# Means of three contexts by column sums and an adding product, a later wait of VectorE, an earlier table load

## The chip, the cores and the metric

The kernel runs on one core of a Trainium2 chip. Times are device microseconds of one execution. Three timed runs of the kernel before gave a median of 3357.83 us (3356.09 to 3358.71). The profile and the trace are of one further execution.

## The reference, cut to what matters

Input x is 4 batches of 512 tokens with 512 channels. Three recurrent layers (layer norm, token shift, mixing by small weights, a recurrence of 32 heads, a feed part) are followed by an attention layer over a context of 1024 positions per batch. The attention normalizes each context position over its 512 channels before keys and values are made:

```python
mu = jnp.mean(x, axis=-1, keepdims=True)
var = jnp.mean(jnp.square(x - mu), axis=-1, keepdims=True)
return (x - mu) * jax.lax.rsqrt(var + LN_EPS) * gamma + beta
...
a = _layer_norm(audio_kv, ln_gamma, ln_beta)
Q = (hidden_states @ Wq.T)...; K = (a @ Wk.T)...; V = (a @ Wv.T)...
attn = jax.nn.softmax(scores, axis=-1)
return hidden_states + jnp.tanh(gate) * out
```

The mean over channels is what the change computes in another way, for the contexts of batches 1 to 3.

## The kernel before, in words

All is held with channels on the 128 partitions: the 512 channels are four blocks (k = 0 to 3) of 128. The order of every engine's work is written out by hand, and the engines meet by semaphores. PSUM tiles are handed out in rings: each ring owns some banks, and a tile takes the bank of the tile as many places before it in the ring, so it waits until that one has been emptied.

**The start.** SyncE issues the load of x's first unit, then five small loads (parameters, edges, first states, the attention's norm parameters, the gate; one semaphore, start_loaded), then the first layer's small weights. GpSimd and VectorE build constants (ones, identity, pick, fold, pick4), counted by const_ready; TensorE, ScalarE and SyncE wait until all CONSTS of them are there. The first layer norm then goes from engine to engine: column sums of x on TensorE (L614), a copy on ScalarE (L1079), the product with pick4 that adds the four blocks (L637), the subtraction on VectorE (L1473), the square on ScalarE (L1082), sums (L620), square root (L1084), reciprocal (L1476), spread (L626), product with x (L1479), then the affine on ScalarE (L1088), the shift (L1493) and the mixture (L1484) on VectorE. ScalarE waits for start_loaded ahead of the affine (L1316), VectorE already ahead of all its work (L1464). ScalarE clears v_m, rz and one column of d_in behind the affine; its tables are loaded where a function first needs another set.

**The attention.** The work is 256 turns, 64 per batch. In turn n TensorE makes the scores of head n (L894); every fourth turn it also multiplies the last block of four heads with the values (L913, L922); then it transposes the probabilities of turn n-3 (L904), in two halves, one into a bank of t_ring that ScalarE empties (L1279), one into a bank of d_ring that VectorE empties (L1742). VectorE takes the maximum of the scores (L1737), ScalarE the exponential (L1286). Scores have two slots, so the scores of turn n wait for the exponential of turn n-2. Keys, queries, values, outputs and the next batch's norm stand beside these turns: BESIDE says in which turn TensorE makes each tile, and it does so at the end of the turn. VectorE and ScalarE take such a tile at the start of their next turn. d_ring has two banks, shared by the blocks' outputs, the transposes' second halves and all tiles beside.

The norm of the next context stands there as mean0 and mean1 (turn 42), var (46), rstd0 and rstd1 (50). A mean is four products of 128x512 with ones, one per block, added up in one bank (L853). Because every entry of ones is 1/512, each partition of the bank holds the mean. VectorE subtracts it (`centred`, L1696), ScalarE squares both halves behind the exponential of its turn (`square`, L1249), and TensorE sums the squares with 32-column weights, one group of 32 output partitions per quarter (L837). SyncE loads the context (L495) once the last keys of the batch before are made (turn 34); TensorE waits for it ahead of mean0.

Of the kernel before, what the change touches and what calls it, by code (L numbers as in the profile page):

```python
# [10 lines left out]
ACT = mybir.ActivationFunctionType  # L11
AX_X = mybir.AxisListType.X

P = 128
# [3 lines left out]
KT = E // P  # L18
# [32 lines left out]
AD = E // AH  # L51
# [16 lines left out]

BESIDE = {0: [(0, "v5")], 1: [(0, "v6")], 2: [(0, "v7")], 4: [(0, "k10")], 6: [(0, "k11")], 8: [(0, "q1")], 10: [(-1, "wo0")], 14: [(-1, "wo1")],
# [3 lines left out]
FIRST = ["mean0", "mean1", "var", "q0", "rstd0", "rstd1", "k00", "k01"] + [f"v{n}" for n in range(5)]  # L73
PARTS = ["q0", "k00", "k01"] + [f"{w}{e}{n}" for e in range(1, KT) for w, n in (("k", 0), ("k", 1), ("q", ""))]
# [17 lines left out]

def other_tiles():
    def of(b, name):
        return [] if name == "var" else [(b, name, "act" if name[0] == "v" else "dve")]

    tiles = []
    for name in FIRST:
        tiles += of(0, name)
    for n in range(HEADS + LAG + 1):  # L100
        tiles += [(n // HPT - 1, "out", "dve")] if n % HPT == HPT - 1 and n >= HPT else []
        tiles += [(n - LAG, "t", "dve")] if 0 <= n - LAG < HEADS else []
        for b, name in beside(n):
            tiles += of(b, name)
    return tiles + [(B - 1, f"wo{m}", "dve") for m in range(KT)]
# [26 lines left out]
F_ACT = ["kk0", "kk1"]  # L132
OUT_PE = ["b00", "b01", "b10", "b20", "b21", "b30"]

CONSTS = 10


def laid_out():
# [111 lines left out]
def build(nc, a):  # L250
    ctx = ExitStack()
    with ctx:
        def sb(name, shape, dt=F32):
            return ctx.enter_context(nc.sbuf_tensor(name, shape, dt))
# [6 lines left out]
        ones = sb("ones", [P, P])  # L261
        pick = sb("pick", [P, B, P])
        fold = sb("fold", [P, DM])
        eps = sb("eps", [P, 1])

        lnp = sb("lnp", [P, 2 * KT])
# [12 lines left out]
        def view(name, pattern=None, **dims):  # L279
            at, size = AT_AT[name]  # L280
            after = at - SIDE_AT - SIDE_COLS
            v = rest[:, after:after + size] if after >= 0 else mem[:, at:at + size]
            return v.rearrange(pattern, **dims) if pattern else v
# [19 lines left out]
        xl, lm, sxa = unit("xl"), unit("lm"), unit("sxa")  # L303
# [19 lines left out]
        d_in = part_of("d_in", "p (k j c) -> p k j c", k=2, c=ROW)  # L323
# [18 lines left out]
        const_ready = sem("const_ready")  # L342
        zeroed = sem("zeroed")
        start_loaded = sem("start_loaded")
# [88 lines left out]

        def squares(b, sh):
            return ay if sh == 0 else ao[b % 2]

        def part(name, n):

# [158 lines left out]
        def _(pe):  # L597
# [230 lines left out]
            def batch_tile(b, name):  # L828

                if name == "var":  # L830
                    t = opened(t_ring, b, name)
                    for sh in range(2):
                        pe.wait_ge(ln_act.sem, ln_act.at(b, f"sq{sh}"))
                    for k in range(KT):
                        for c in range(4):
                            src = squares(b, c // 2)[:, k, SQ * (c % 2):SQ * (c % 2) + SQ]
                            last = mm(t[AD * c:AD * c + AD, 0:SQ], ones[:, 0:AD], src, start=k == 0, stop=k == KT - 1, skip_group_check=True)  # L837
                    t_ring.fill(last, b, name)
                    return
                t = opened(d_ring, b, name)  # L840
                if (b, name) == (0, "mean0"):

                    pe.wait_ge(*a_ring.empty_at(ITS - 1, "g1"))
                    pe.wait_ge(*a_ring.empty_at(ITS - 1, "w2g1"))
                if b == 0 and name in ("k00", "q0", "v0", "wo0"):
                    of = "w" + name[0] if name[0] != "w" else "wo"
                    pe.wait_ge(at_loaded[of], 16)
                if name[:4] == "mean":
                    sh = int(name[4])
                    if sh == 0:  # L850
                        pe.wait_ge(cx_loaded, 16 * (b + 1))
                    for k in range(KT):
                        last = mm(t, ones[:], an[:, k, 512 * sh:512 * sh + 512], start=k == 0, stop=k == KT - 1)  # L853
                elif name[:4] == "rstd":
                    sh = int(name[4])
                    pe.wait_ge(ln_dve.sem, ln_dve.at(b, "rc"))
                    for o in range(2):
                        last = mm(t[:, SQ * o:SQ * o + SQ], pick[:, 2 * sh + o, :], astd, start=True, stop=True, skip_group_check=True)
                elif name[0] == "k":
                    e, sh = int(name[1]), int(name[2])  # L860
                    if e == 0:
                        pe.wait_ge(ln_act.sem, ln_act.at(b, f"an{sh}"))
                    for k in range(KT):
                        last = mm(t, wk[:, k, P * e:P * e + P], an[:, k, 512 * sh:512 * sh + 512], start=k == 0, stop=k == KT - 1)  # L864
                elif name[0] == "q":
                    e = int(name[1])
                    if e == 0:
                        pe.wait_ge(xq_loaded, 16 * CHUNKS * (b + 1))
                    for k in range(KT):
                        last = mm(t, wq[:, k, P * e:P * e + P], xq[:, k, :], start=k == 0, stop=k == KT - 1)  # L870
                elif name[0] == "v":
                    st = int(name[1])
                    for k in range(KT):
                        last = mm(t, an[:, k, P * st:P * st + P], wv[:, k, :], start=k == 0, stop=k == KT - 1)  # L874
                else:
                    m = int(name[2])
                    pe.wait_ge(*d_ring.empty_at(KT * TT * b + KT * TT - 1, "out"))
                    for k in range(KT):
                        last = mm(t, wo[:, k, P * m:P * m + P], ao[b % 2][:, k, :], start=k == 0, stop=k == KT - 1)  # L879
                d_ring.fill(last, b, name)  # L880
# [187 lines left out]
        def _(act):  # L1068
            f = nc.scalar.activation
            act.wait_ge(const_ready, CONSTS)  # L1070

            def filled(tiles, it, name):
                act.wait_ge(tiles.full, tiles.full_at(it, name))
                return tiles.bank(it, name)
# [164 lines left out]
                    act.wait_ge(*c_ring.empty_at(it, f"fk{n}"))  # L1239
                    f_act.inc(f(part_of("sxc")[:, cols], part_of("sxc")[:, cols], ACT.Square), it, f"kk{n}")  # L1240

            def square(b, sh):
                act.wait_ge(*d_ring.empty_at(b, f"mean{sh}"))
                if b and sh == 0:

                    act.wait_ge(out_stored, 16 * KT * (b - 1))
                    if b >= 2:
                        act.wait_ge(d_ring.full, d_ring.full_at(b - 2, f"wo{KT - 1}"))
                ln_act.inc(f(squares(b, sh), an[:, :, 512 * sh:512 * sh + 512], ACT.Square), b, f"sq{sh}")  # L1249

            def deviation(b):
                t_ring.empty(f(astd, filled(t_ring, b, "var")[:, 0:SQ], ACT.Sqrt, bias=eps[:]), b, "var")
# [42 lines left out]
            def after(b, name):  # L1295
                if name[0] in "kq":
                    first_part(b, name)
                elif name == "var":
                    deviation(b)
                elif name[0] == "v":  # L1300
                    values_of(b, int(name[1]))

# [20 lines left out]
            f(gate[:, 1:2], gate[:, 0:1], ACT.Tanh).then_inc(gate_ready, 1)  # L1323
            cleared(part_of("v_m"))
            cleared(part_of("rz"))
            f(d_in[:, :, :, 0:1], ones[:, 0:64].rearrange("p (k j o) -> p k j o", k=2, o=1), ACT.Copy, scale=0.0).then_inc(zeroed, 1)
            for s in range(-1, ITS + 2):
                e, c, b, n = s - 2, s - 1, s, s + 1
                has_e, has_c, has_b, has_n = 0 <= e < ITS, 0 <= c < ITS, 0 <= b < ITS, n < ITS
# [124 lines left out]
        def _(dve):  # L1454
# [6 lines left out]
            nc.vector.tensor_reduce(fold[:], ident[:].rearrange("p (b h) -> p h b", b=B), AX_X, ALU.add).then_inc(const_ready, 1)  # L1461
            dve.wait_ge(const_ready, 9)
            nc.vector.tensor_copy(pick4, fold[:, 0:1].broadcast_to((P, P))).then_inc(const_ready, 1)
            dve.wait_ge(start_loaded, 16 * 5)  # L1464

            def filled(tiles, it, name):
                dve.wait_ge(tiles.full, tiles.full_at(it, name))
                return tiles.bank(it, name)
# [18 lines left out]
            def norm_a(it, which):  # L1487
                layer = layer_of(it)
                if which in ("m1", "rc", "xn"):
                    norm(it, which, a_ring, a_dve, a_act, xl, xl, std_a)  # L1490
                if which == "sx":
                    dve.wait_ge(a_act.sem, a_act.at(it, "pad"))
                    a_dve.inc(tt(sxa, xa_a[:, :, 0:TC], xa_a[:, :, PAD:PAD + TC], ALU.subtract), it, "sx")  # L1493
                if which == "lm":
                    dve.wait_ge(a_dve.sem, a_dve.at(it, "sx"))
                    a_dve.inc(mixture(lm, sxa, xa_a, lambda k: par(layer, MAAX, k)), it, "lm")
# [267 lines left out]
                elif name[:2] == "wo":  # L1764
                    gated_out(b, int(name[2]))

            for n in ("m1", "rc", "xn", "sx", "lm"):
                norm_a(0, n)
            for s in range(-1, ITS + 2):
                e, c, b, n = s - 2, s - 1, s, s + 1  # L1770
# [231 lines left out]
```

## Time and profile before

| | |
|---|---|
| median of three timed runs | 3357.83 us |
| the profiled execution | 3359.69 us, of which the span in the trace is 3358.0 us |
| TensorE, matmuls | 3205.9 us busy, 95% of the span |
| VectorE | 2628.4 us, 78% |
| ScalarE | 1884.6 us, 56% |
| mean granted clock of TensorE | 0.987 of full |

Matmuls are pipelined, and their ends are modelled, so the busy share of TensorE is an upper figure. More is to be had from the chain of work that ended last, and from the timeline: it lists an engine's instructions with their start and length, and, in brackets, the idle time ahead of one and what ended it. On TensorE a matmul in fp32 is two instructions. Neighbouring rows of one engine overlap by about 0.1 us.

### The profile page before, as it was taken

Reading aid. Unit: us, or ns where it says so; the run is one execution under the profiler, and the core shown is the slowest. Engines: PE = TensorE matmul, PEld = TensorE weight load, DVE = VectorE, ACT = ScalarE, POOL = GpSimd, SP = SyncE. Lnnn points to the kernel's source line nnn. Section 1 sums busy time; section 2 is a strip of 40 time slices with the busy share of each in tenths; the row PEclk is TensorE's granted clock in tenths of the full one; section 3 lists DMA queues with packets and bytes.
Section 4 is the critical chain, followed back from the end, with each engine's and each line's share of the span. In section 5 each row is a group of like instructions: output and inputs, shape, how many; then the busy total and the mean of one; then the engine's idle time right before and its main releaser. Section 6 shows DMA issues by size and latency. Waiting matters only on the chain.

```text
span 3358.0 us, 77396 instructions
## 1 busy us (share of the span) xinstructions
PE 3205.9 (95%) x33056; PEld 2390.2 (71%) x33056; DVE 2628.4 (78%) x3721; ACT 1884.6 (56%) x3113; POOL 226.0 (7%) x457
## 2 busy tenths in 40 slices
PE   6889999999999999999999999998999999998998
PEld 4667777777777777777777777776566666665666
DVE  2888888989888888888888898987447567566566
ACT  2556555565565555555555555554346656556555
POOL 0000000000000000000000000000101010010110
PEclk8889999999999999999999999999999999999999
DMA  3113322333333223333332233324324234133221
GB/s 117 60 70 114 114 101 98 121 139 106 110 114 114 103 97 123 121 117 114 114 114 101 98 119 125 103 106 159 107 57 116 51 75 111 32 89 103 62 68 48
DMA packets 91924, 336.82 MB, mean 100 GB/s; under 512 B 16704, under 2 KB 37824, under 8 KB 65600
## 3 DMA queue, kind: packets, MB, share of 16 engines
q0 software_dynamic: 39936, 234.91, 21.6%
q1 hardware_dynamic: 51216, 93.68, 8.7%
q8 instruction: 265, 4.34, 0.5%
q10 hardware_dynamic: 432, 3.28, 0.2%
q14 instruction: 75, 0.61, 0.1%
HBM read 252.11 MB, written 16.78 MB: 80 GB/s over the span
## 4 chain that ended last, share of the span: by engine, by line
PE 73%; DVE 21%; ACT 3%; issue 1%; DMA 1%; SPq 0%; DVEq 0%; ACTq 0%
PE psum L729 31%; DVE rw L1647 6%; PE psum L738 6%; PE psum L904 5%; PE psum L922 3%; DVE rw L1630 3%; PE psum L874 3%; PE psum L864 3%; PE psum L779 3%; PE psum L894 3%; DVE rw L1529 2%; DVE psum L1737 2%; PE psum L879 2%; DVE rw L1535 2%; PE psum L682 2%; PE psum L803 1%
## 5 line engine op out<-in xcount | busy, mean ns | idle before, releaser
L729 PE MATMUL psum<-rw 128*128 128x256 f32 x6144 | 1412.7, 385 | 10.3 <-DVE rw L1535 4.9
L729 PEld LDWEIGHTS psum<-rw 128*128 128x128 f32 x6144 | 1150.8, 191 | 214.1 <-issue 42.6
L1647 DVE TENSOR_TENSOR rw<-rw 128x2048 f32<-128x2048 f32 x192 | 432.8, 2286 | 33.4 <-PE psum L803 30.3
L1737 DVE CUSTOM_DVE_ANT_0 psum<-psum,mem 128x1024 f32<-128x1024 f32 x256 | 313.4, 1224 | 81.1 <-PE psum L894 80.9
L1286 ACT ACTIVATE rest<-psum,mem 128x1024 f32<-128x1024 f32 x256 | 284.9, 1113 | 80.1 <-DVE mem L1737 78.4
L1195 ACT ACTIVATE rw<-psum 128x512 f32<-128x512 f32 x192 | 199.3, 1150 | 128.8 <-PE psum L779 128.8
L904 PE MATMUL psum<-ident,rest 128*128 128x128 f32 x2048 | 269.4, 275 | 0.2 <-ACT mem L1279 0.2
L904 PEld LDWEIGHTS psum<-ident,rest 128*128 128x128 f32 x2048 | 235.0, 141 | 38.5 <-issue 13.1
L1529 DVE SCALAR_TENSOR_TENSOR rw<-psum,rw 128x256 f32<-128x256 f32 x480 | 196.1, 475 | 83.4 <-PE psum L695 43.5
L1921 POOL DMA_DIRECT2D rw<-big_dram x192 | 101.2, 528 | 2309.6 <-PE psum L729 2275.7
L894 PE MATMUL psum<-side 128*128 128x512 f32 x512 | 211.8, 495 | 23.0 <-ACT rest L1286 20.7
L738 PE MATMUL psum<-rw 128*128 128x512 f32 x432 | 221.5, 632 | 12.7 <-ACT rw L1157 7.9
L1279 ACT ACTIVATE mem<-psum 128x512 f32<-128x512 f32 x256 | 151.9, 594 | 144.6 <-PE psum L904 144.6
L1630 DVE TENSOR_TENSOR_SCAN rw<-rw 128x2112 f32<-128x2112 f32 x48 | 218.3, 4549 | 7.4 <-ACT rw L1195 7.4
L1088 ACT ACTIVATE rw<-rw 128x256 f32<-128x256 f32 x192 | 99.8, 590 | 215.1 <-DVE rw L1479 215.1
L1742 DVE COPY mem<-psum 128x512 f32<-128x512 f32 x256 | 175.7, 686 | 37.1 <-PE psum L904 37.1
L803 PE MATMUL psum<-rw 128*32 128x128 f32 x6144 | 196.6, 278 | 4.6 <-DVE rw L1647 4.6
L1212 ACT ACTIVATE rw<-rw 128x1024 f32<-128x1024 f32 x96 | 190.3, 2035 | 0.0
L803 PEld LDWEIGHTS psum<-rw 128*32 128x32 f32 x6144 | 163.0, 111 | 37.7 <-issue 25.2
L1617 DVE TENSOR_TENSOR rw<-psum,rw 128x512 f32<-128x512 f32 x168 | 113.5, 688 | 91.6 <-PE psum L738 89.2
L1936 POOL DMA_DIRECT2D side<-mem x256 | 123.3, 490 | 738.2 <-DVE mem L1713 622.0
L738 PEld LDWEIGHTS psum<-rw 128*128 128x128 f32 x432 | 74.3, 194 | 107.5 <-issue 82.1
(153 smaller groups left out, 4421.3 us busy)
## 6 DMA issues: line engine op xcount, KB each, us to landing
rw<-big_dram POOLq DMA_DIRECT2D x192, 1024.0 KB, 5.2
side<-mem POOLq DMA_DIRECT2D x256, 128.0 KB, 4.3
rw<-xs_dram SPq DMA_DIRECT2D x32, 512.0 KB, 3.5
side<-mem SPq DMA_DIRECT2D x256, 64.0 KB, 2.1
rw<-rw SPq DMA_DIRECT2D x192, 64.0 KB, 1.9
xs_dram<-rw SPq DMA_DIRECT2D x24, 512.0 KB, 5.3
rw<-x_dram SPq DMA_DIRECT2D x16, 512.0 KB, 3.6
mem<-xs_dram SPq DMA_DIRECT2D x16, 512.0 KB, 4.4
```

Of the source, the lines that this page charges most:

```text
L729: last = mm(t[:, o * TC:(o + 1) * TC], big[:, k, P * m:P * m + P], src[:, k, 0:TC], start=k == 0, stop=k == KT - 1, skip_group_check=True)
L738: b_ring.fill(mm(t, blk, src, start=True, stop=True), it, name)
L803: last = mm(t[32 * q:32 * q + 32, o, s, :], rz[:, k, c, 32 * m:32 * m + 32], s_bd[:, half, NM * i + m, :], start=False, stop=c == 3, skip_ ...
L894: last = mm(t[:, sh, :], q_side[group % 2][:, h, P * q:P * q + P].bitcast(F32R), k_side[group % 2][:, h, sh * 512:sh * 512 + 512].bitcast( ...
L904: last = nc.tensor.transpose(tokens(t, o), tokens(probs[:, n % HPT, :], first + o), ident[:])
L1195: b_ring.empty(f(to, t, ACT.Copy), it, f"U{pair}{q}")
L1212: state_act.inc(f(to, s_in[:, k % 2, :, 0:NC], ACT.Copy), it, f"t{k}")
L1286: s_ring.empty(f(probs[:, n % HPT, :].rearrange("p (a s) -> p a s", a=2), s_ring.bank(n, "s"), ACT.Exp, scale=-1.0, bias=mx[:, n % 8:n % 8 ...
L1529: last = stt(to[:, m, :], t[:, o * TC:(o + 1) * TC], par(layer, MAAS, KT * FAN[s] + m), sxa[:, m, :], ALU.add, ALU.mult)
L1630: state_dve.inc(nc.vector.tensor_tensor_scan(s_flat, d_flat, s_flat, 0.0, ALU.mult, ALU.add), it, f"scan{pair}")
L1647: state_dve.inc(tt(s_bd[:, half, :, :].rearrange("p c (h j) -> p c h j", h=4), own, place, ALU.mult), it, f"b{k}{half}")
L1737: maxima.inc(nc.vector.tensor_tensor_reduce(t, t, mbias.rearrange("p (a s) -> p a s", a=2), 1.0, 3.4e38, ALU.add, ALU.min, accum_out=mx[:, ...
```

## The change

Three things change.

1. For batches 1 to 3, two tiles sum0 and sum1 are added to the d_ring in turn 39, and mean0 and mean1 move from turn 42 to 41. A sum tile has the four blocks' column sums side by side: block k's sums of 512 positions stand on the partitions 32k to 32k+31. ScalarE copies it to SBUF, into the buffer of the second square. A mean tile is then one product of that copy with add4, a constant that picks the rows 0, 32, 64 and 96. Batch 0 keeps its way.
2. VectorE's wait for start_loaded moves from ahead of its work to behind the first three steps of the first norm (m1, rc, xn).
3. ScalarE's clearing of d_in's column moves to the front of its program, where it waits for the constants only.

The constant add4 is one more copy on VectorE, so CONSTS is 11.

```diff
-          42: [(1, "mean0"), (1, "mean1")], 46: [(1, "var")], ...
+          39: [(1, "sum0"), (1, "sum1")], 41: [(1, "mean0"), (1, "mean1")], 46: [(1, "var")], ...
...
-        return [] if name == "var" else [(b, name, "act" if name[0] == "v" else "dve")]
+        return [] if name == "var" else [(b, name, "act" if name[0] == "v" or name[:3] == "sum" else "dve")]
...
-CONSTS = 10
+CONSTS = 11
...
+        def sums(b):
+            return view(f"ao{b % 2}")
...
-                if name[:4] == "mean":
+                if name[:3] == "sum":
+                    sh = int(name[3])
+                    if sh == 0:
+                        pe.wait_ge(cx_loaded, 16 * (b + 1))
+                    for k in range(KT):
+                        last = mm(t[AD * k:AD * k + AD, :], ones[:, 0:AD], an[:, k, 512 * sh:512 * sh + 512], start=True, stop=True, skip_group_check=True)
+                elif name[:4] == "mean" and b:
+                    sh = int(name[4])
+                    pe.wait_ge(*d_ring.empty_at(b, f"sum{sh}"))
+                    last = mm(t, add4[:], sums(b)[:, 512 * sh:512 * sh + 512], start=True, stop=True)
+                elif name[:4] == "mean":
...
             act.wait_ge(const_ready, CONSTS)
+            f(d_in[:, :, :, 0:1], ones[:, 0:64].rearrange("p (k j o) -> p k j o", k=2, o=1), ACT.Copy, scale=0.0).then_inc(zeroed, 1)
...
-            def square(b, sh):
-                act.wait_ge(*d_ring.empty_at(b, f"mean{sh}"))
-                if b and sh == 0:
+            def summed(b, sh):
+                if sh == 0:
                     act.wait_ge(out_stored, 16 * KT * (b - 1))
                     if b >= 2:
                         act.wait_ge(d_ring.full, d_ring.full_at(b - 2, f"wo{KT - 1}"))
+                t = filled(d_ring, b, f"sum{sh}")
+                d_ring.empty(f(sums(b)[:, 512 * sh:512 * sh + 512], t, ACT.Copy), b, f"sum{sh}")
+
+            def square(b, sh):
+                act.wait_ge(*d_ring.empty_at(b, f"mean{sh}"))
+                if b and sh == 0:
+                    act.wait_ge(out_stored, 16 * KT * (b - 1))
...
             cleared(part_of("rz"))
-            f(d_in[:, :, :, 0:1], ones[:, 0:64].rearrange("p (k j o) -> p k j o", k=2, o=1), ACT.Copy, scale=0.0).then_inc(zeroed, 1)
...
-            dve.wait_ge(start_loaded, 16 * 5)
+            nc.vector.tensor_copy(add4[:], fold[:, 0:1].broadcast_to((P, P))).then_inc(const_ready, 1)
...
-            for n in ("m1", "rc", "xn", "sx", "lm"):
+            for n in ("m1", "rc", "xn"):
+                norm_a(0, n)
+            dve.wait_ge(start_loaded, 16 * 5)
+            for n in ("sx", "lm"):
                 norm_a(0, n)
```

## Rows read from the trace of the kernel before

**Rows 1.** The page: shares of the chain that ended last, by engine.

```profile
PE 73%; DVE 21%; ACT 3%; issue 1%; DMA 1%; SPq 0%; DVEq 0%; ACTq 0%
```

**Rows 2.** Timeline, first 25 us: start, length (us), engine, line, operation, idle before.

```profile
3.26 0.23 DVE L1463 COPY rw<-fold 128x128 f32<-128x128 f32 x1
3.62 0.43 SPq L457 DMA_DIRECT2D rw<-small_dram  x1
...
4.40 1.08 PE L614 MATMUL psum<-rw,ones 128*32 128x256 f32 x8 [4.40 <-DMA rw<-x_dram]
5.59 1.28 ACT L1079 ACT_TABLE_LOAD   x1 [5.59 <-PE psum L614]
6.88 0.38 ACT L1079 ACTIVATE rw<-psum 128x256 f32<-128x256 f32 x1
...
7.32 1.22 PE L637 MATMUL psum<-rw 128*128 128x256 f32 x2 [1.84 <-ACT rw L1079]
14.14 1.22 DVE L1473 TENSOR_TENSOR rw<-rw,psum 128x1024 f32<-128x1024 f32 x1 [10.65 <-DMA gate<-gate_dram]
...
21.18 2.07 ACT L1088 ACTIVATE rw<-rw 128x256 f32<-128x256 f32 x4 [3.11 <-DVE rw L1479]
```

**Rows 3.** The chain in order of time, 2450 to 3250 us: start, length.

```profile
3050.18 6.87 PE psum L853 x16
```

**Rows 4.** Timeline of TensorE, turn 46 of context 1, turns 40 to 46 of context 3.

```profile
2600.93 1.22 PE L894 MATMUL psum<-side 128*128 128x512 f32 x2 [3.58 <-ACT rest L1286]
...
2603.79 2.19 PE L837 MATMUL psum<-mem,ones 128*32 128x256 f32 x32
...
3045.11 0.71 PE L894 MATMUL psum<-side 128*128 128x512 f32 x2
...
3057.35 0.27 PE L913 MATMUL psum<-ident,mem 128*128 128x128 f32 x1
...
3059.43 1.10 PE L904 MATMUL psum<-ident,rest 128*128 128x128 f32 x8
3060.29 0.71 PE L894 MATMUL psum<-side 128*128 128x512 f32 x2
...
3067.06 0.73 PE L894 MATMUL psum<-side 128*128 128x512 f32 x2 [3.58 <-ACT rest L1286]
...
3068.59 1.93 PE L837 MATMUL psum<-mem,ones 128*32 128x256 f32 x32
```

**Rows 5.** Timeline of ScalarE, turns 39 to 44 of context 3.

```profile
3044.95 0.60 ACT L1279 ACTIVATE mem<-psum 128x512 f32<-128x512 f32 x1 [2.19 <-PE psum L904]
3045.45 1.11 ACT L1286 ACTIVATE rest<-psum,mem 128x1024 f32<-128x1024 f32 x1
...
3061.71 3.71 ACT L1249 ACTIVATE mem<-mem 128x2048 f32<-128x2048 f32 x2
```

**Rows 6.** DMA issues: count, KB each, median us to landing; first 30 us, whole span.

```profile
rw<-small_dram SPq DMA_DIRECT2D x1, 1216.0 KB, 14.1
...
mem<-ctx_dram SPq DMA_DIRECT2D x3, 2048.0 KB, 11.0
```

**Rows 7.** Stretches: us, busy us of each engine (instructions), granted clock, DMA share, GB/s.

```profile
30.00:40.00 10.00, 5.39 (x35) 2.43 (x34) 4.62 (x12) 1.47 (x5) 0.00 (x0) 0.71 0.01 2
...
2602.00:2604.00 2.00, 2.00 (x13) 1.66 (x15) 1.39 (x3) 1.42 (x4) 0.00 (x0) 0.50 0.03 8
```

**Rows 8.** Timeline of SyncE, context 3.

```profile
3030.18 0.34 SPq L495 DMA_DIRECT2D mem<-ctx_dram  x1
```

**Rows 9.** Timeline of VectorE, turns 40 to 43 of context 3.

```profile
3046.00 1.22 DVE L1737 CUSTOM_DVE_ANT_0 psum<-psum,mem 128x1024 f32<-128x1024 f32 x1
...
3047.14 0.68 DVE L1742 COPY mem<-psum 128x512 f32<-128x512 f32 x1
3047.74 1.22 DVE L1737 CUSTOM_DVE_ANT_0 psum<-psum,mem 128x1024 f32<-128x1024 f32 x1
...
3057.08 2.29 DVE L1696 TENSOR_TENSOR mem<-mem,psum 128x2048 f32<-128x2048 f32 x1 [1.15 <-PE psum L853]
```

More of the change, by code:

```diff
@@ L263, in build @@
         fold = sb("fold", [P, DM])
+        add4 = sb("add4", [P, P])
         eps = sb("eps", [P, 1])
@@ L1240, in feed @@
                     f_act.inc(f(part_of("sxc")[:, cols], part_of("sxc")[:, cols], ACT.Square), it, f"kk{n}")
+            def summed(b, sh):
+                if sh == 0:
+                    act.wait_ge(out_stored, 16 * KT * (b - 1))
+                    if b >= 2:
+                        act.wait_ge(d_ring.full, d_ring.full_at(b - 2, f"wo{KT - 1}"))
+                t = filled(d_ring, b, f"sum{sh}")
+                d_ring.empty(f(sums(b)[:, 512 * sh:512 * sh + 512], t, ACT.Copy), b, f"sum{sh}")
             def square(b, sh):
@@ L1246, in square @@
                     act.wait_ge(out_stored, 16 * KT * (b - 1))
-                    if b >= 2:
-                        act.wait_ge(d_ring.full, d_ring.full_at(b - 2, f"wo{KT - 1}"))
                 ln_act.inc(f(squares(b, sh), an[:, :, 512 * sh:512 * sh + 512], ACT.Square), b, f"sq{sh}")
@@ L1299, in after @@
                     deviation(b)
+                elif name[:3] == "sum":
+                    summed(b, int(name[3]))
                 elif name[0] == "v":
```

2 rows, old and new, of the table BESIDE are left out of this document.

## The prediction

> **What bounds the kernel now.** I read the page first. In the chain of work that ended last [rows 1] TensorE holds nearly three quarters and VectorE a fifth, so a change pays where it shortens TensorE's stream or a stretch in which TensorE stands idle. The change touches two such places, each read in the timeline. The first is the start [rows 2]: VectorE's first subtraction waits for the gate's load until 14.14, although its product was done at 7.32 + 1.22 = 8.54. Nothing else runs meanwhile, so this is a pure stall of the whole core. The second is the means of contexts 1 to 3 [rows 3]: 16 matmul instructions that the chain counts at 6.87 us, three times. The attention's cadence there is not TensorE's alone: right behind the means TensorE waits 3.58 us for ScalarE's exponential, which stands in ScalarE's queue behind two squares of 3.71 us together [rows 4, 5]. So a shorter mean helps only as far as the two other engines follow.
>
> **The start.** Three edits act here.
>
> *The table load.* ScalarE's first instruction is now the clearing of d_in, which waits for the constants alone. These are ready at 3.26 + 0.23 = 3.49; the added copy for add4 has the form of that row, so it costs at most another 0.23 and takes them to 3.7 [rows 2]. The load of 1.28 us then runs from 3.7 to 5.0, and the clearing of 64 elements, which I put at no more than L1079's 0.38, to 5.4. The first sums fill at 4.40 + 1.08 = 5.48, so the copy starts at about 5.6 instead of 6.88: 1.28 us earlier. The later constants cost TensorE nothing, as its first matmul waits for x until 4.40, 0.7 us after 3.7. If that cover were gone the cost would be 0.23 at most. The clearing leaves its old place behind the affine, where ScalarE's next step is one that TensorE has to feed first; I count nothing for it.
>
> The rows show the copy starting right behind its table load, 5.59 + 1.28 = 6.87 [rows 2]. The Trainium skill, page "ScalarE: Activation LUTs", section "What ACT_TABLE_LOAD costs", adds a drain of about 1.38 us to a load of 1.283 us. By that, an estimate, the copy would come 2.66 us earlier; the next load would cap the start's gain at 7.04 us (below), and the sum would be 0.2 us lower. The row shows no such drain, and I go by the row.
>
> *The waits.* The product then runs from about 6.04 to 7.26, and VectorE's first subtraction can begin at 14.14 - 6.84 = 7.30, as it no longer waits for the five small loads. Behind it hang the square, the variance sums, the square root, the reciprocal, the spread and the product with x, which end at 21.18 where ScalarE starts the affine: 21.18 - 14.14 = 7.04 us, all of it work in series. This chain now ends at 21.18 - 6.84 = 14.34. What is late next: ScalarE's affine waits for the same five loads, and the last of them, the gate, is what ended VectorE's wait at 14.14 [rows 2]. That is 0.2 us before 14.34, so the gain stays **6.84 us**. If the gate landed later, both kernels would shift and the gain would grow to 7.04 at most; 1 us earlier leaves it at 5.8. Next is the small weights' load, landed at 3.62 + 14.1 = 17.7 [rows 2, 6]. It is wanted behind the affine (14.34 + 2.07 = 16.4), the shift and the mixture, each at least as long as the subtraction of the same size, 1.22: not before 18.8. It does not bind. The wait put in front of VectorE's shift has only its own stream behind it, and that needs the affine anyway, so it costs nothing.
>
> From the affine on the program is unchanged until context 1, and the later loads are triggered by the engines' own progress, so the 6.84 us stays to the end. An edge of the range: TensorE's granted clock lies between its levels in the early stretches [rows 7], so a shift may move a rise. The three timed runs spread over 2.6 us, and I take 1.5 us either way.
>
> **The means.** Per context (three of them):
>
> *TensorE.* 8 matmuls of 128x512 go, 6.87 us, 0.86 each [rows 3]. In come eight of 128*32 (four column groups at a time) and two of 0.86. The variance row has the sums' form: 32 instructions of 256 columns in 1.93 us, the same columns as 16 of 512 [rows 4]. So the sums cost 1.93, 0.96 each. Bounds: 1.72, if four groups cost just what one matmul does (2 x 0.86), and 6.87, if they run one after another; I take the variance row, which is the nearest. TensorE's work falls from 6.87 to 1.93 + 1.72 = 3.65, by 3.2 us.
>
> By the page "TensorE: Matmul & The Clock Gate" of the Trainium skill, section "Measured speedup vs the span model", packing pays less than its factor: 3.07 times for four row tiles, 2.38 for three column tiles. By 3.07, an estimate, the sums would take 6.87/3.07 = 2.24 us, and the time would rise by 3 x 0.3 = 0.9 us if all of it counted. The variance row shows 3.56 times, and I keep it.
>
> *ScalarE* gets two copies of 128x512 out of PSUM, 0.5 us each to the next instruction (L1279's, 0.59 long) [rows 5].
>
> *The context.* It is wanted three turns earlier. It is issued at 3030.18 and lands about 11.0 us later, at 3041.2; sum0 starts at 3045.11 [rows 4, 6, 8]. 3.9 us remain, so it costs nothing; above a landing of 14.9 us each us is one of waiting.
>
> *The order.* I replay turns 39 to 46 of context 3 from these durations, zero being 3045.11. TensorE: scores 0.56 (0.71 long, less what overlaps the next), transposes 0.85 (3059.43 to 3060.29), weighted block with its small transpose 2.1 (3057.35 to 3059.43) [rows 4]. VectorE: maximum 1.14 (3046.00 to 3047.14; some 0.15 more until ScalarE has it), copy 0.6 (3047.14 to 3047.74), centring 2.2 (2.29 long) [rows 9]. ScalarE: copy 0.5 (3044.95 to 3045.45), exponential 1.1, squares 3.7 [rows 5].
> Sum0 runs 0 to 0.96, sum1 1.0 to 1.96, turn 40's scores and transposes to 3.4, turn 41's to 4.8, mean0 to 5.6. Mean1 needs the bank of turn 38's transposes, which VectorE frees only at 6.3, so it ends at 7.2. The centrings run at 6.6 to 8.8 and 8.8 to 11.0. Turn 42's transposes need the bank of mean0, so they end at 9.3; turn 43's scores end at 9.9. Its weighted block needs turn 39's copy, which stands in VectorE's queue behind both centrings and maximum 42: 12.8. It ends at 14.7, turn 40's transposes at 15.6, turn 44's scores at 16.1. Turn 41's transposes need the bank that ScalarE frees with the copy of the inverse sums, behind exponential 42 (12.3 to 13.4) and the squares (to 17.1): they start at 17.4. Turn 45's scores wait for exponential 43 until 19.1, turn 46's for exponential 44 until 20.8. In the trace they start at 3067.06 - 3045.11 = 21.95. So of 3.2 us saved **1.2 us** arrive: the centrings and the squares, which keep their length, take the rest as waits (0.6 for mean1, 0.6, 2.8, 1.3, 0.9). Behind it comes the variance, where TensorE bounds again and VectorE is a little behind as before; I let 1.2 stand. Three contexts: 3.6 us. Bounds: 9.7 (all of 3 x 3.2) and, if two more contexts meet the slow clock told of below and nothing else is won, a loss of some 3.
>
> **Sum.** The profiled execution has 3359.69 us (span 3358.0, 1.7 around it), 1.86 above the median of the runs. 3359.69 - 6.84 - 3.6 = 3349.25 for it; off the median, 3357.83 - 10.4 = **3347.4 us**.
>
> **Rivals.**
> *All of TensorE's saving counts.* For: TensorE has by far the largest share of the chain [rows 1]. Against: the 3.58 us of waiting for ScalarE right behind the means [rows 4]. 3357.83 - 6.84 - 9.66 = 3341.3.
> *The attention gives nothing, the start alone does.* For: the replay ends with waits, and one slip of an engine takes 1.2 us. The clock may fall as well: behind such a wait in context 1 the granted clock was at 0.50 for 2 us, the lower level of 1.2 GHz, and from turn 46's scores to the end of the variance it took 5.05 us there (2600.93 to 2603.79 + 2.19) against 3.46 in context 3 [rows 4, 7]. Twice 1.6 us more would take nearly all of the 3.6 away: 3350.6 to 3351.0.
> *The start gives nothing.* For: ScalarE still waits for the same gate load. Against: that wait comes 7.04 us of series work later. 3357.83 - 3.6 = 3354.2.
> *Slower: the column groups run one after another.* Place: the sums; price 6.87 - 1.93 = 4.94 us per context, on TensorE's path: 3347.4 + 14.8 = 3362.2. It is slower than before from sums of 1.93 + 10.4/3 = 5.4 us on. Against it: the variance, of the same form, at over three times that speed [rows 4].
>
> **How the numbers follow.** Chances: forecast 0.56, all of TensorE's saving 0.14, attention nothing 0.16, start nothing 0.07, slower 0.07 (a late context and like waits counted with it). The range reaches from the second case with a little clock, 3341.0, to above the third, 3353.0; left out are the last two. About 0.2%, 6.7 us, is what a measurement here can tell from no change. Faster than 3351.1: most of the forecast (0.52), all of the second, half of the third: 0.74. Slower than 3364.5: 0.03. Between: 0.23.
>
> **What would show it.** VectorE's first subtraction at about 7.3 us and the affine at 14.3; a wait of the affine for the gate would prove that step short. ScalarE's first table load ahead of the first sums. Sums of about 1.9 us per context, context loads landed before them, and turn 46's scores some 20.8 us after turn 39's transposes, with the longest wait of TensorE at turn 43's weighted block. The forecast is wrong if the contexts gain over 2.5 us or under 0.3 each, or if the early clock loses more than 2 us.

## The result, and the profile after

| | before | changed kernel |
|---|---|---|
| median of eight timed runs | 3361.02 us (3356.09 to 3368.65) | 3351.16 us (3348.01 to 3353.55) |
| the profiled execution | 3359.69 us | 3352.87 us |
| its span | 3358.0 us | 3351.1 us |

The ratio is 0.9966, with a 95% interval of 0.9954 to 0.9979: of 3361.02 us that is 11.4 us less than before (7.1 to 15.5; the two medians lie 9.9 us apart), where the sum gave 10.4. The time lies in the range. The runs of before came out higher than the three that were known ahead (3361.02 against 3357.83), which is most of the distance between 3347.4 and 3351.16.

The two profiled executions differ by 6.8 us only. That is 3.6 us less than the sum for this pair; most of it is the clock of one execution against that of another, as is told further down.

The start of the changed kernel, in the same view as [rows 2]:

```profile
0.81 1.28 ACT L1086 ACT_TABLE_LOAD   x1 [0.81 <-PEq L2020]
...
3.40 0.29 DVE L1488 COPY add<-fold 128x128 f32<-128x128 f32 x1
...
3.73 0.31 ACT L1086 ACTIVATE rw<-ones 128x64 f32<-128x64 f32 x1 [1.63 <-DVE add L1488]
...
4.60 1.08 PE L618 MATMUL psum<-rw,ones 128*32 128x256 f32 x8 [4.60 <-DMA rw<-x_dram]
5.74 0.38 ACT L1095 ACTIVATE rw<-psum 128x256 f32<-128x256 f32 x1 [1.70 <-PE psum L618]
...
7.44 1.22 DVE L1497 TENSOR_TENSOR rw<-rw,psum 128x1024 f32<-128x1024 f32 x1 [3.74 <-PE psum L641]
...
14.83 2.08 ACT L1104 ACTIVATE rw<-rw 128x256 f32<-128x256 f32 x4 [3.46 <-DMA gate<-gate_dram]
```

VectorE's first subtraction begins at 7.44 instead of 14.14, and what it waits for is the product. The affine (last row) begins at 14.83 instead of 21.18, 6.35 us earlier, and this time it is the gate's load that ends its wait: ScalarE idles 3.46 us ahead of it, against 3.11 in [rows 2] where the product ended the wait, so the gate costs 0.35 us.

TensorE around the means of context 3, in the view of [rows 4]; turn 39's transposes end at 3036.78 + 0.85 = 3037.63:

```profile
3036.78 1.09 PE L918 MATMUL psum<-ident,rest 128*128 128x128 f32 x8
3037.81 1.92 PE L857 MATMUL psum<-mem,ones 128*32 128x512 f32 x16
...
3042.44 1.02 PE L861 MATMUL psum<-mem,add 128*128 128x512 f32 x2
3044.06 1.13 PE L861 MATMUL psum<-mem,add 128*128 128x512 f32 x2 [0.60 <-DVE mem L1766]
...
3046.61 0.66 PE L918 MATMUL psum<-ident,rest 128*128 128x128 f32 x4 [0.52 <-DVE mem L1720]
...
3050.64 1.96 PE L936 MATMUL psum<-mem 128*32 128x128 f32 x64 [2.80 <-DVE mem L1766]
...
3055.10 1.06 PE L918 MATMUL psum<-ident,rest 128*128 128x128 f32 x8 [1.01 <-ACT mem L1316]
3056.59 0.73 PE L908 MATMUL psum<-side 128*128 128x512 f32 x2 [0.43 <-ACT rest L1309]
...
3058.36 0.73 PE L908 MATMUL psum<-side 128*128 128x512 f32 x2 [0.17 <-ACT rest L1309]
3059.90 1.93 PE L841 MATMUL psum<-mem,ones 128*32 128x256 f32 x32
```

The two sums take 1.92 us, a mean's two instructions 1.0 to 1.1 by their length. In place of the one wait of 3.58 us in [rows 4] there are six, and the longest, 2.80 us, stands ahead of turn 43's weighted block and is ended by VectorE's copy of turn 39 (L1766). The scores of turn 46 begin at 3058.36 - 3037.63 = 20.73 us after turn 39's transposes. In the kernel before it was 21.95.

What holds them, on VectorE and ScalarE, in the views of [rows 9] and [rows 5]:

```profile
3044.27 4.48 DVE L1720 TENSOR_TENSOR mem<-mem,psum 128x2048 f32<-128x2048 f32 x2
3048.66 1.23 DVE L1761 CUSTOM_DVE_ANT_0 psum<-psum,mem 128x1024 f32<-128x1024 f32 x1
...
3049.81 0.69 DVE L1766 COPY mem<-psum 128x512 f32<-128x512 f32 x1
```

```profile
3049.98 1.11 ACT L1309 ACTIVATE rest<-psum,mem 128x1024 f32<-128x1024 f32 x1 [3.26 <-DVE mem L1761]
...
3051.09 3.70 ACT L1272 ACTIVATE mem<-mem 128x2048 f32<-128x2048 f32 x2
3054.69 0.26 ACT L1316 ACTIVATE mem<-psum 128x128 f32<-128x128 f32 x1
```

Both centrings run back to back (4.48 us), then maximum 42, then the copy that TensorE waits for. ScalarE waits 3.26 us for the same maximum, and then runs the squares for 3.70 us ahead of the small copy (L1316) that frees TensorE's next bank.

The granted clock (second last but two) in stretches of 4 us of the changed kernel, as in [rows 7]:

```profile
2584.00:2588.00 4.00, 2.45 (x48) 2.48 (x52) 2.60 (x5) 3.10 (x4) 0.00 (x0) 0.57 0.74 250
...
2628.00:2632.00 4.00, 3.58 (x5) 1.65 (x6) 2.10 (x4) 1.32 (x3) 0.00 (x0) 0.62 0.00 0
2820.00:2824.00 4.00, 4.00 (x61) 3.62 (x54) 0.71 (x3) 4.00 (x5) 0.00 (x0) 0.57 0.29 95
3092.00:3096.00 4.00, 3.60 (x5) 1.50 (x6) 2.09 (x4) 1.31 (x3) 0.00 (x0) 0.64 0.00 0
```

It fell towards the lower level (1.2 GHz, 0.50) four times in the contexts, each time behind a wait of TensorE. The profile of before shows one such fall, in context 1.

### The profile page after: what moved, and what is told of

Its sections match the earlier page's. It is cut to its first block, busy times and chain, and to the rows that moved or that the text cites. A ratio compares the mean times of both kernels' runs of the same rounds, so it can differ in the third digit from the quotient of the medians.

```text
span 3351.1 us, 77435 instructions
## 1 busy us (share of the span) xinstructions
PE 3201.9 (96%) x33068; PEld 2386.8 (71%) x33068; DVE 2629.2 (78%) x3722; ACT 1888.0 (56%) x3119; POOL 226.1 (7%) x457
## 4 chain that ended last, share of the span: by engine, by line
PE 73%; DVE 22%; ACT 2%; issue 2%; DMA 1%; SPq 0%; DVEq 0%; ACTq 0%
PE psum L733 31%; PE psum L742 6%; DVE rw L1671 6%; PE psum L918 5%; PE psum L936 4%; DVE rw L1654 3%; PE psum L888 3%; PE psum L878 3%; PE psum L783 3%; PE psum L908 2%; DVE rw L1553 2%; DVE psum L1761 2%; PE psum L893 2%; DVE rw L1559 2%; PE psum L807 2%
## 5 line engine op out<-in xcount | busy, mean ns | idle before, releaser
L1302 ACT ACTIVATE mem<-psum 128x512 f32<-128x512 f32 x256 | 151.8, 594 | 141.9 <-PE psum L918 141.9
L1766 DVE COPY mem<-psum 128x512 f32<-128x512 f32 x256 | 175.8, 687 | 37.7 <-PE psum L918 37.7
```

## The experiments

Ratios are against runs of the kernel before on the same chip, with a 95% interval. "The distance" is that from the end of turn 39's transposes to the scores of turn 46, read from TensorE's timeline in contexts 1 to 3. "The stretch" is the time from that end in context 1 to the end of the execution, so it holds all that the new means can change.

**The table load alone (e4_table).**

```diff
             act.wait_ge(const_ready, CONSTS)
+            f(d_in[:, :, :, 0:1], ones..., ACT.Copy, scale=0.0).then_inc(zeroed, 1)
...
-            f(d_in[:, :, :, 0:1], ones..., ACT.Copy, scale=0.0).then_inc(zeroed, 1)
```

> The kernel before with the clearing of d_in and its table load alone moved to the front. My theory: the first copy 1.28 us earlier, but the first subtraction still at 14.1 us, where the gate's load ends VectorE's wait: 0 us less. Rival (the table load is on the path by itself): 1.28 us less, first subtraction before 13.5.

Measured: ratio 1.0004 (0.9995 to 1.0013). The first copy and the first subtraction in its timeline:

```profile
5.69 0.38 ACT L1080 ACTIVATE rw<-psum 128x256 f32<-128x256 f32 x1 [1.86 <-PE psum L614]
...
15.62 1.22 DVE L1473 TENSOR_TENSOR rw<-rw,psum 128x1024 f32<-128x1024 f32 x1 [12.13 <-DMA gate<-gate_dram]
```

The copy comes 1.2 us earlier and nothing follows from it: VectorE waits 12.13 us for the gate. That load landed at 15.6 here, at 14.1 in the profile of before and at 13.8 in e2_means.

**VectorE's wait alone (e3_wait).**

```diff
-            dve.wait_ge(start_loaded, 16 * 5)
...
-            for n in ("m1", "rc", "xn", "sx", "lm"):
+            for n in ("m1", "rc", "xn"):
+                norm_a(0, n)
+            dve.wait_ge(start_loaded, 16 * 5)
+            for n in ("sx", "lm"):
```

> The kernel before with VectorE's wait alone moved; the table load stays ahead of the first copy. My theory: the first subtraction at 8.6 us, the affine 7.04 us later at 15.6, so the gate's load (landed at 14.1 to 14.9) is no longer what it waits for; 5.5 us less than before. Rival (the gate's load sets the affine in any case): the affine at 14.1 to 14.9 us, as in the kernel with both edits.

Measured: ratio 0.9977 (0.9966 to 0.9988). The subtraction begins at 8.71, and the affine 7.05 us later, behind the product:

```profile
8.71 1.22 DVE L1472 TENSOR_TENSOR rw<-rw,psum 128x1024 f32<-128x1024 f32 x1 [5.23 <-PE psum L637]
...
15.76 2.07 ACT L1088 ACTIVATE rw<-rw 128x256 f32<-128x256 f32 x4 [3.11 <-DVE rw L1478]
```

So the affine follows the chain of series work. But the gate landed at about 15.6 us in this execution, only 0.1 us ahead of it, so this run alone does not rule the rival out; e1_start, the next one, does.

**Both edits of the start (e1_start).** The two diffs above together.

> The kernel before with the two edits of the start alone (later wait of VectorE, earlier clearing with its table load); the means are made as before. My theory (start and contexts add up): the first subtraction at 7.3 to 7.5 us, the affine at 14.3 to 14.9, 6.3 to 6.8 us less than before (ratio 0.998), contexts unchanged at 21.95 us from turn 39's transposes to turn 46's scores. Rival A (the whole of the measured 0.34% is the start's, the contexts give nothing): 11 us less, ratio 0.9966. Rival B (the start's gain is lost again in the recurrent layers): within 1 us of before.

Measured: ratio 0.9977 (0.9969 to 0.9986), 7.7 us of 3360.59. The subtraction begins at 7.25, and the distance stays at 21.94 to 21.95. The gate landed at about 13.1 us here, and the affine begins more than 1 us later, behind the product:

```profile
14.29 2.07 ACT L1089 ACTIVATE rw<-rw 128x256 f32<-128x256 f32 x4 [3.11 <-DVE rw L1478]
```

Rival B falls, and rival A's 0.9966 lies just outside the interval. Against e3_wait the affine is 1.47 us earlier, but the timed runs don't tell the two kernels apart; their intervals are wider than that.

**The means alone (e2_means).** The changed kernel with both diffs above undone.

> The changed kernel with the two edits of the start undone: only the means of contexts 1 to 3 are made by sums and an adding product. My theory: turn 46's scores 20.7 us behind turn 39's transposes instead of 21.95, so 1.2 us less per context, 3.6 in all (ratio 0.999), and first subtraction at 14.1 as before. Rival A (contexts give nothing): same time, 0 to 1 us. Rival C (all of TensorE's saving counts): 9.7 us less (ratio 0.997).

Measured: ratio 0.9986 (0.9977 to 0.9994), 4.7 us. The distance is 20.72 and 20.81 us in contexts 3 and 2, and 21.84 in context 1. The first subtraction stands at 13.89, with the gate. Neither "nothing" nor 9.7 us (0.997, just below the interval) fits; 3.6 does. The product of the two ratios, 0.9977 x 0.9986 = 0.9963, lies in the interval of the whole change, as it would if the parts add up.

**The changed kernel again (after_again).**

> The changed kernel itself, unaltered, for comparison on the same chip. My theory: 0.3% less than before (ratio 0.9955 to 0.9975), turn 46's scores 20.7 to 20.8 us behind turn 39's transposes, or 1 us more where the granted clock falls in between. Rival (the measured gain was partly luck of the runs): ratio 0.998 or more.

Measured: ratio 0.9967 (0.9955 to 0.998). The distance is 21.76, 20.81 and 20.73 us: two contexts as expected and context 1 the 1 us longer. The rival's 0.998 lies at the very end of the interval. The affine began at 14.32 here, behind the product, with no wait for the gate.

**The affine waits for its own loads only (e5_early).**

```diff
-            sp.dma_start(part_of("s_first"), a["s_first"]).then_inc(start_loaded, 16)
+            sp.dma_start(part_of("s_first"), a["s_first"]).then_inc(later_loaded, 16)
...
-            act.wait_ge(start_loaded, 16 * 5)
+            act.wait_ge(start_loaded, 16 * 2)
...
+            act.wait_ge(later_loaded, 16 * 3)
             f(gate[:, 1:2], gate[:, 0:1], ACT.Tanh)...
```

(The norm parameters and the gate go to later_loaded as well, and VectorE's wait falls to two loads.)

> The changed kernel, with the affine and the shift waiting for the two loads that they read (parameters, edges) and not for the first states, the norm parameters and the gate; these three have a semaphore of their own, waited for ahead of the gate's tanh. My theory (in the changed kernel the chain of series work and the gate's load end within 0.5 us of each other): the affine directly behind the product at 14.3 to 14.4 us, no wait for a load, and 0 to 1 us less than the changed kernel. Rival (the loads still bind, the small weights or the parameters): the affine or the first product of the mixture later than in the changed kernel.

Measured: ratio 0.997 (0.9958 to 0.9982), not to be told from the changed kernel's 0.9967 in the same series. The affine stands behind the product:

```profile
14.30 2.07 ACT L1105 ACTIVATE rw<-rw 128x256 f32<-128x256 f32 x4 [3.11 <-DVE rw L1505]
```

The gate landed at about 14.3 us here, so the changed kernel would hardly have waited for it either. Where it lands late, the wait is worth some tenths of a microsecond (0.35 in the profile after, 0.60 in that of e6_squares).

**The squares apart (e6_squares).** The second square stands behind the exponential of turn 44.

```diff
-                for b, name in beside(n - 1):
-                    if name[:4] == "mean":
-                        square(b, int(name[4]))
+                for b, name in beside(n - 1):
+                    if name == "mean0":
+                        square(b, 0)
+                for b, name in beside(n - 3):
+                    if name == "mean1":
+                        square(b, 1)
```

> The changed kernel, with the second square of contexts 1 to 3 two turns later on ScalarE, behind the exponential of turn 44 instead of 42. My theory (the two squares in a row hold the inverse sums, the exponentials and so TensorE): turn 46's scores 18.9 us behind turn 39's transposes instead of 20.8, and 1.5 us less per context to the variance, 4.5 in all. The wait of turn 43's weighted block for VectorE stays at 2.8 us. Rival A (the centrings alone hold it): 20.8 stays, same time as the changed kernel. Rival B (the clock's falls eat it): the distance falls but the time stays within 1 us.

Measured: ratio 0.9966 (0.9953 to 0.9978). The distance falls to 19.20 and 19.19 us in contexts 2 and 3 (20.46 in context 1), near the 18.9 expected. But the variance starts 21.48 us behind turn 39's transposes in context 3 (3064.13 - 3042.65), against 22.27 in the changed kernel: 0.8 us earlier and not 1.5. The time is that of the changed kernel in the same series (0.9967), as rival B had it.

```profile
3055.65 1.95 PE L936 MATMUL psum<-mem 128*32 128x128 f32 x64 [2.80 <-DVE mem L1769]
...
3061.84 0.73 PE L908 MATMUL psum<-side 128*128 128x512 f32 x2 [0.27 <-ACT rest L1309]
...
3064.13 1.93 PE L841 MATMUL psum<-mem,ones 128*32 128x256 f32 x32 [0.69 <-ACT mem L1302]
```

The first row is the wait of the weighted block, 2.80 us as before, so that one is VectorE's. The last shows what the expectation missed: the variance takes the bank that held the transposed probabilities of turn 42, and ScalarE's copy of these (L1302) now stands behind the second square. The stretch is 776.3 us, against 778.5 in after_again; 2 us is under what the timed runs can tell here.

**One mean per turn (e7_mean1).**

```diff
-          ... 41: [(1, "mean0"), (1, "mean1")], 46: ...
+          ... 41: [(1, "mean0")], 42: [(1, "mean1")], 46: ...
```

> The changed kernel, with mean1 one turn later (turn 42) than mean0 (41), so that turn 42's maximum and the copy of turn 39 stand between the two centrings, and the second square follows in the next turn. My theory (the weighted block waits for the copy that stands behind both centrings): its wait falls from 2.8 us to under 0.5, a wait of 1.8 us for the first centring appears at mean1 instead, and turn 46's scores come 18.7 us behind turn 39's transposes instead of 20.8: 2 us less per context, 6 in all. Rival (the two centrings and the squares are a fixed length that TensorE waits out anyhow): 20.8 stays within 0.5.

Measured: ratio 0.9948 (0.9935 to 0.996). The distance is 18.72, 18.73 and 18.72 us in the three contexts. The wait that was expected is there, and nothing stands ahead of the weighted block:

```profile
3043.29 1.12 PE L861 MATMUL psum<-mem,add 128*128 128x512 f32 x2 [1.81 <-DVE mem L1720]
...
3045.12 1.96 PE L936 MATMUL psum<-mem 128*32 128x128 f32 x64
...
3053.05 0.73 PE L908 MATMUL psum<-side 128*128 128x512 f32 x2 [1.78 <-ACT rest L1309]
```

So the saving that the changed kernel leaves behind is indeed lost in the order of VectorE's queue: with maximum 42 and the copy of turn 39 between the centrings, TensorE gets 2 us more per context out of the same work (3 us in context 1, where the clock no longer falls behind the means). The stretch is 771.3 us, 7.2 less than in after_again.

**The new order with the old means (e10_order).** The kernel before with both edits of the start and with mean0 in turn 41, mean1 in turn 42; no sums, no add4.

> The kernel before with both edits of the start, and with the order of the run before this one (mean0 in turn 41, mean1 in turn 42), but each mean made as before by four products of 128x512, with no sums, no copies and no add4. It tells what the cheaper mean itself is worth once the order is mended. My theory (by the same replay): turn 46's scores 20.6 us behind turn 39's transposes, against 18.7 with the sums: the sums are worth 1.9 us per context in this order, and the order alone 1.3 against the kernel before; ratio about 0.9965. Rival (the order does it all and the sums nothing): 18.7 here too, ratio 0.995.

Measured: ratio 0.996 (0.9948 to 0.9973); the distance is 20.92 us in all three contexts.

```profile
3038.76 3.70 PE L853 MATMUL psum<-mem,ones 128*128 128x512 f32 x8 [1.04 <-DVE mem L1695]
...
3050.68 0.73 PE L894 MATMUL psum<-side 128*128 128x512 f32 x2 [1.78 <-ACT rest L1287]
```

So the order alone gives 1.0 us per context (21.95 to 20.92) with means that still take all of their TensorE time, nearly what the sums gave in the old order (1.2), and the sums give 2.2 us on top of it (20.92 to 18.72). The rival falls. In the timed runs this kernel, which has no sums, is not slower than the changed kernel (0.996 against 0.9967 and 0.9966). Its stretch is 774.4 us, 4 less than in after_again; its granted clock stayed at full through all three contexts, so a part of this is the clock's.

**All together (e8_all).** One mean per turn, the second square behind the exponential of turn 44, the affine waiting for its own loads.

> The changed kernel with mean0 in turn 41 and mean1 in turn 42, the second square behind the exponential of turn 44 instead of 43, and the affine waiting only for the loads that it reads. My theory: turn 46's scores 17.3 us behind turn 39's transposes, but the variance then waits for the second square and starts 1.2 us earlier than with the first of these edits alone; 3.7 us less in all than that kernel, and 0 to 0.7 from the start; ratio about 0.9936. Rival (the second square's place no longer matters, as the variance waits for it anyway): ratio 0.9948 as with the first edit alone.

Measured: ratio 0.9941 (0.9927 to 0.9955), median 3340.26 us: the lowest ratio of all, though its interval still meets that of the changed kernel (0.9954 to 0.9979). In context 3 the distance is 3043.99 - 3026.71 = 17.28 us, as expected, and the variance starts 19.57 us behind turn 39's transposes against 20.25 in e7_mean1: 0.7 us earlier where 1.2 were expected, with the wait that e6_squares had shown:

```profile
3043.99 0.73 PE L909 MATMUL psum<-side 128*128 128x512 f32 x2 [0.33 <-ACT rest L1310]
...
3046.28 1.93 PE L842 MATMUL psum<-mem,ones 128*32 128x256 f32 x32 [0.69 <-ACT mem L1303]
```

The stretch is 767.5 us, 3.8 less than in e7_mean1, but the timed runs leave it open whether the last two edits gain anything.

## Why the prediction was right, point by point

The start is sized rightly, and the replay of the contexts holds in two of three. Three steps missed: where the table load ran, what arrives in context 1, and the clock, which the sum put at nothing.

**The start, table load.** The copy came earlier as forecast (5.74 instead of 6.88), but by another road. The load was forecast from 3.7 to 5.0, behind the wait for the constants. It ran at 0.81: it stands ahead of that wait, and only the clearing itself waited (3.73). The step was wrong in its place and without effect on the sum. That the load alone gives nothing is shown by e4_table.

By the page "ScalarE: Activation LUTs", section "What ACT_TABLE_LOAD costs", of the Trainium skill the copy should have gained a drain of 1.38 us more. From e3_wait (7.02) to e1_start (5.55) it gained 1.47 us, of which 0.13 are x's earlier landing; no run here shows the drain.

**The start, waits.** 6.84 us were forecast, with the gate 0.2 us ahead of the affine. The profile shows 6.35: the gate landed at about 14.8 and held the affine for 0.35 us, and x's first unit landed 0.2 us later than before (4.60 against 4.40). In after_again and e1_start the gate was not the last (the affine at 14.32 and 14.29). The forecast said that a later gate moves both kernels; over the profiles the gate landed between 13.1 us (e1_start) and 15.6 (e3_wait, e4_table); the kernel before pays for each of these, and the changed one only from 14.3 on. By this the gain lies between 5.9 and 7.04, and 7.7 was measured for the start alone, with 4.7 to 10.4 in its interval.

**It stays to the end.** Between the two profiles, nearly. Measured at one product of each unit (L671 before, L675 after), the gain was 6.22 us in the first of 24 units and 5.28 in the last, then 6.70 at the variance of context 0. But one pair of profiles can't show it, because leads of this size come and go between executions: at that last unit e4_table, whose start gained nothing, leads the profile of before by 5.9 us, and after_again leads the changed kernel's first profile by 6.1. The cause of this drift is open. What carries the step is the timed e1_start, 7.7 us at the end.

**TensorE's work.** The sums were put at 1.93 us, bounded by 1.72 and 6.87; they take 1.92. The column groups run side by side, and the slower rival falls by this row alone. With the two means the row lengths add up to 1.92 + 1.02 + 1.13 = 4.07 us, against 7.03 in the kernel before: about 3 us saved, where 3.2 were forecast.

**The order.** Here the replay can be compared number by number: 0.6 us of waiting for mean1 (0.60), 0.6 for the transposes made in turn 42 (0.52), 2.8 for the weighted block (2.80), 1.3 for the transposes made in turn 44 (1.01), 0.9 for turn 45's scores (0.43), 20.8 for turn 46's scores (20.73 in context 3, 20.81 in context 2).

Context 1 missed. Its distance is 21.82 us against 21.94 before, so 0.1 us arrived and not 1.2; the forecast itself had named a gain under 0.3 us as a sign of being wrong. The waits up to the weighted block are the same there, but behind the one of 2.80 us the clock was at 0.57, and the block took 3.64 us instead of 1.96:

```profile
2585.55 3.64 PE L936 MATMUL psum<-mem 128*32 128x128 f32 x64 [2.80 <-DVE mem L1766]
...
2594.37 0.73 PE L908 MATMUL psum<-side 128*128 128x512 f32 x2 [0.41 <-ACT rest L1309]
```

after_again, e2_means and e5_early have 21.76 to 21.84 us at this place, so it is no accident of one execution. The context's load was no bound: it landed 9.1 to 12.0 us after its issue, before the 14.9 from which it would count. So of about 3 us saved on TensorE 1.2 came through in contexts 2 and 3, and e7_mean1 and e10_order show that the rest is lost to the order of the queues. The page "TensorEngine Tiling (Array Packing)" of the Trainium skill, section "PSUM Bottleneck", says that tiling speeds up TensorE but not the evacuation of PSUM. These runs agree in part: the longest new wait, 2.80 us, is one for VectorE to empty PSUM, but e7_mean1 removes it by another order at the same speed.

**The sum and its own execution.** The sum for the profiled execution was 3349.25; it took 3352.87. The start fell short of its term by half a microsecond; the rest is the clock's, for which the sum has no term. At the reciprocal behind context 1's variance the changed kernel led by 8.15 us, at the next product of the outputs (L879, L893) by 6.45; in between stands the fall at 2628 us. Behind context 3 it led by 8.70, and at the end by 6.9, with the fall at 3092.

The stretch shows it without the start. In the four profiles with the sums in this order (after, after_again, e2_means, e5_early) it is 778.4 to 778.6 us. With the old means in the old order it is 779.0 in the profile of before, 784.4 in e3_wait, 785.4 in e4_table and 786.3 in e1_start. The clock fell behind the wait of 3.58 us in one context of the first of these, and in all three contexts of the other three; the profile of before was a favourable one. In the kernels with the sums it never fell at that place. There it fell behind the wait of 2.80 us in contexts 1 and 2, and at a product of the next batch's keys (L878 in the changed kernel, 5.40 us instead of 3.67) in contexts 1 and 3, in all four profiles (with the old means in that order, once in e1_start and once in e4_table). So the falls move with the change, which is worth 0.5 us in the contexts against the profile of before and 5.8 to 7.9 us against the three others. Why an execution of the old means has one fall or three stays open.

The forecast had priced a fall at 1.6 us, but as a rival only, and only as a loss. That its 3.6 us for the contexts lies near the 4.7 of e2_means (2.0 to 7.7) is therefore in part luck: the distances alone give 0.12 + 1.13 + 1.22 = 2.5 us, and what the clock adds depends on the execution.

**The rivals.** All of TensorE's saving (9.7 us in the contexts): the distance of 20.7 to 20.8 us speaks against it, as does e2_means. Contexts nothing: e2_means stays under 1 with its whole interval. Start nothing: e1_start. Slower: the sums' row.

## What to carry to other kernels

A saving on the busiest engine is worth what the other engines' queues let through. Replay the few instructions behind it, in each queue, with the bank that each waits for; such a replay from rows gave waits here to a few tenths of a microsecond where the clock stayed at full, and it also found the edit (one mean per turn) by which 2 us more per context came. That order with the old, dearer means (e10_order) did no worse in the timed runs than the cheaper means in the old order. When a wait is moved off the front of an engine's program, subtract the time at which the same wait is next asked for: here 7.04 us of series work stood between, and 7.04 was the cap.

## What the runs showed of the hardware

In the changed kernel ScalarE's first table load did not wait for the semaphore ahead of its instruction: it ran at 0.81 us, and the instruction itself at 3.73. In the kernel before the first load began only at 5.59, behind the product that its instruction waits for; no run shows what makes the difference. A load of half a kilobyte, issued sixth in its queue, landed 10.0 to 12.5 us after its issue over the twelve profiles, and in the kernel before it set the wait for all five small loads. And TensorE's granted clock fell behind its waits in some executions and not in others, at the same place of the same work: behind the means of contexts 2 and 3 it stayed at full in the profile of before and fell in that of e4_table (0.50 and 0.73 over 4 us):

```profile
2828.00:2832.00 4.00, 4.00 (x26) 2.52 (x28) 1.98 (x3) 3.40 (x6) 0.00 (x0) 0.50 0.00 0
3064.00:3068.00 4.00, 3.60 (x30) 2.20 (x34) 1.83 (x3) 3.90 (x9) 0.00 (x0) 0.73 0.02 6
```
